# A megakernel's second attention: its folded values made behind the experts instead of in front of them

## The chip, the cores and the metric

One core of a Trainium2 chip runs the whole program. The metric is device microseconds of that core from start to end of one launch; the number given for a kernel is the median of several runs.

## What is computed

Four layers, each an attention over a context of 77 rows and a feed-forward part, on x of 16 batches x 128 tokens x 128 columns, all float32. What matters here is the end of the first layer and the start of the second:

```python
x = x + _L0_xattn_ref(_layernorm(x, axis=-1), ctx_768, ...)
x = x + _L0_ffn_ref(_layernorm(x, axis=-1), ...)      # 8 experts, top 2, capacity 320 rows each
x = x + _L1_xattn_ref(_layernorm(x, axis=-1), ctx_768, ...)   # 16 heads of 64, Wo folded into Wv
...
    k = encoder_hidden_states @ Wk
    v = encoder_hidden_states @ Wv
    ...
    out = out.transpose(0, 2, 1, 3).reshape(B, S, H * Dh)
    out = out @ Wo + bo
```

Since `out @ Wo` is a sum over heads of probabilities x (v_h @ Wo_h), the kernel makes for each of the 1232 context rows and each head the product u = ctx @ (Wv_h @ Wo_h) + bo/16 once, 2048 floats a row, and the attention then weighs these rows directly. They depend on the context and the weights alone, not on x.

## The kernel before, in words

Five engines each run one instruction list (a block function each: sync, gpsimd, tensor, scalar, vector), and semaphores tie them together. Each list is in order, so an instruction that waits holds up all behind it on its engine.

The order of TensorE (`pe`) from the end of the first attention on is: `prepare_m(1)` and `pe_route` (the router's logits), four small transposes, `make_t(0, 1)`, `pe_rank` (places of the tokens in the experts' rows), `make_t(1, H)` (the second attention's folded keys, 48 banks, L905, into `T_all`), `prepare_g(1)` (Wv and Wo folded per head: transposes L876, products L884), `value_chunk(c)` for c = 0 to 9 (L892, four banks of 512 columns a chunk, each bank two matmul instructions), the transposes of the experts' rows (L1309, 20 tiles in 5 banks), the loop over 8 experts (`hidden` L1319, `outputs` L1332), a wait for all experts (L1344), `narrow_kv(ATT[2])` (the third attention's keys and values, L1249 and L1253), and `pe_attention(ATT[1])`, which begins with `merge` (L953: the two gathered, scaled expert rows of a token are added in PSUM).

All of these up to the experts and `narrow_kv` share a ring of four PSUM banks, the helper class `Turns`: TensorE `claim`s and `fill`s banks in its order, ScalarE `take`s and `empty`s them in the same order. So ScalarE's list has the same stages in the same order. Its part of `value_chunk` (L1441) copies four banks into `u_rows[c % 2]` (the tiles RV and RM), and then issues the store of the chunk, 1 MB, to `u` in HBM (L1438); before a chunk's first copy it waits until the store of two chunks before has landed (`rows_free`, L1431). Its part of `prepare_g` holds L1425 as well. Ahead of `narrow_kv` it waits for all ten stores (L1703), since the copies go into RM; behind it come a table load (L1501) and `scale_rows` (L1498).

`STAGE_END` (L447 to L454) lists how many banks of the ring are done at the end of each stage; other engines wait on `emptied` by it.

The experts' input comes this way: VectorE's `route` writes the places; GpSimd's `scatter` (L763) issues 32 indirect DMAs of 128 rows each from XN to `rows` in HBM and waits for all; SyncE waits for all (L550) and loads the rows back in three pieces of 4, 8 and 8 tiles (L552) into RA; the transposes L1309 wait for these pieces. The experts' output goes through `o0` (VectorE, L2141 and L2143) and two stores an expert from GpSimd (L807, L808) to `outs`. GpSimd then runs `pool_attention(ATT[1], RT[0])`, which gathers (L789) from `outs` into a ring of four tiles `got`; the first four gathers wait only for the stores, the fifth and sixth for the first token tile's `combine` (L1889, VectorE), and so on.

SyncE's order behind L552 is: b2's load, the experts' weights, `load_u` for three batches of the second attention (L518, L520; it waits for the experts' last `hidden` and for the chunk stores 0 and 1), the loads of the next feed-forward part's weights (L577 to L579), a wait for the end of `narrow_kv` (stage "kv2", L581), 24 small moves of `v_rows` (L583), and `load_u` for the other 13 batches.

Tiles that the stages share: RH holds `GT` (the folded weights, read by L892) and later `hT0` (the experts' hidden values); RP holds `wvT`, `bufT` (the experts' transposed rows) and `u_keys`; RM holds the chunks, and `kT_all`.

Of the kernel before, what the change touches and what calls it, by code (L numbers as in the profile page):

```python
# [29 lines left out]
CAP_ROWS = E * CAP  # L30
# [27 lines left out]
UCHUNKS = -(-UROWS // P)  # L58
# [123 lines left out]
def build(nc, A, out, last_layer=8):  # L182
    ctx = ExitStack()
    with ctx:
# [262 lines left out]
        STAGE_END, filled_n = {}, 0  # L447
        for name, n, layer in (("ct", 4, 1), ("m0", 8, 1), ("g0", 6, 1), ("u0", 4, 1), ("t0", 48, 1),
                               ("u1", 4, 1), ("small", 2, 1), ("m1", 8, 3), ("xn0", 4, 2),
                               ("narrow2", 4, 1), ("t1", 48, 3), ("g1", 6, 3), ("u_all", 4 * UCHUNKS, 3), ("rows", CAP_ROWS // 512, 2), ("kv2", 7, 5), ("mlp1", 3, 4), ("xn1", 4, 4),  # L450
                               ("kv3", 7, 7), ("nat2", NAT_FIRST, 6), ("xn2", 4, 6), ("nat2_rest", 18 - NAT_FIRST, 6), ("xn3", 4, 8)):
            if last_layer >= layer:
                filled_n += n
            STAGE_END[name] = filled_n  # L454
# [383 lines left out]
        def _(pe):  # L838
# [30 lines left out]
            def prepare_g(n):  # L869

                pe.wait_ge(loaded[f"wvo{n}"], 32)
                for half in range(2):
                    b = st.claim()
                    for i in range(4):
                        j = 4 * half + i
                        last = tp(b[:, i * C:(i + 1) * C], wv[:, j * P:(j + 1) * P], ident[0:C, 0:C])  # L876
                    st.fill(last)
                st.settle()
                for q in range(4):
                    b = st.claim()  # L880
                    for i in range(4):
                        h = 8 * (q // 2) + 2 * i + q % 2
                        at = 64 * (h % 2)
                        last = mm(b[0:C, i * D:(i + 1) * D], wvT[at:at + 64, h // 2, :], wo[at:at + 64, h // 2, :],  # L884
                                  start=True, stop=True)
                    st.fill(last)
                st.settle()
# [7 lines left out]
            def value_chunk(c):  # L895
                for j in range(4):
                    b = st.claim()
                    st.fill(value_part(b, c, j))
# [383 lines left out]
            if last_layer >= 2:  # L1282
                pe_route(RT[0], 0)

                pe.wait_ge(loaded["narrow2"], 16 * 7)
                for src in (got[0], got[1]):
                    b = st.claim()
                    st.fill(tp(b[:, 0:P], src[:, :], ident[:, :]))
                for src in (got[2], got[3]):
                    b = st.claim()  # L1290
                    st.fill(tp(b[0:C, 0:P], src[:, 0:C], ident[:, :]))
                st.settle()

                if last_layer >= 3:
                    make_t(0, 1)
                pe_rank(RT[0])
                if last_layer >= 3:
                    make_t(1, H)
                    prepare_g(1)
                    for c in range(UCHUNKS):  # L1300
                        value_chunk(c)

                for q in range(RT[0].tiles // 4):
                    for i, (t0, _) in enumerate(ROW_PIECES):
                        if 4 * q == t0:
                            pe.wait_ge(rows_loaded[i], 16)
                    b = st.claim()
                    for i in range(4):
                        last = tp(b[:, i * P:(i + 1) * P], rows0[:, 4 * q + i, :], ident[:, :])  # L1309
                    st.fill(last)  # L1310
                st.settle()

                def hidden(it, s):
                    e = 2 * it + s
                    pe.wait_ge(w1_loaded[s], 16 * (it + 1))
                    for f in range(4):
                        if not isinstance(e, int) or e > 0:
                            pe.wait_ge(h0_ready, 4 * e + f - 3)
                        mm(bank[f][:, 0:CAP], w1s[s][:, f * P:(f + 1) * P], bufT[:, ds(e * CAP, CAP)],  # L1319
                           start=True, stop=True).then_inc(h0_psum, 1)  # L1320

                def outputs(it, s):
                    e = 2 * it + s
                    pe.wait_ge(w2_loaded[s], 16 * (it + 1))
                    pe.wait_ge(h0_ready, 4 * e + 4)
                    if not isinstance(e, int) or e >= 2:
                        pe.wait_ge(o0_ready, e - 1)
                    ob = bank[4 + s]
                    for q in range(3):
                        n = min(P, CAP - q * P)  # L1330
                        for f in range(4):
                            last = mm(ob[0:n, q * D:(q + 1) * D], hT0[s][:, f, q * P:q * P + n], w2s[s][:, f, :],  # L1332
                                      start=(f == 0), stop=(f == 3))
                    last.then_inc(o0_psum, 1)
                hidden(0, 0)
                hidden(0, 1)
                outputs(0, 0)
                with pe.Fori(1, E // 2) as it:
                    hidden(it, 0)
                    outputs(it - 1, 1)  # L1340
                    hidden(it, 1)
                    outputs(it, 0)
                outputs(E // 2 - 1, 1)
                pe.wait_ge(o0_ready, E)  # L1344
            if last_layer >= 5:
                narrow_kv(ATT[2])
            if last_layer >= 3:
# [53 lines left out]
        def _(act):  # L1401
# [3 lines left out]
            def copy(o, i):  # L1405
                return a(o, i, ACT.Copy)  # L1406
# [13 lines left out]
            def prepare_g(n):  # L1420
                for half in range(2):
                    b = st.take()
                    st.empty(copy(wvT[:, 4 * half:4 * half + 4, :], b[:, 0:4 * C].rearrange("p (j c) -> p j c", j=4)))
                act.wait_ge(loaded["rowsof"], 16 * 5)
                a(GT[C:C + 1, :, :], spread(bo_rows[n][C:C + 1, :].rearrange("c (o d) -> c o d", o=1), 1, H), ACT.Copy, scale=1.0 / H)  # L1425
                for q in range(4):
                    b = st.take()
                    heads = GT[0:C, 8 * (q // 2):8 * (q // 2) + 8, :].rearrange("c (i two) d -> c i two d", two=2)
                    st.empty(copy(heads[:, :, q % 2, :], b[0:C, :].rearrange("p (j d) -> p j d", j=4)))
# [238 lines left out]
            if last_layer >= 2:  # L1668
                act_route(RT[0])
                b = st.take()  # L1670
                st.empty(copy(nwq[0][:, :], b[:, 0:P]))
                b = st.take()
                st.empty(copy(nwo[0][:, :], b[:, 0:P]))
                for half in range(2):
                    b = st.take()
                    v = b[0:C, 0:P].rearrange("c (h e) -> c h e", e=16)
                    copy(nwk[0][0:C, half * 64:half * 64 + 64].rearrange("c (h e) -> c h e", e=8), v[:, :, 0:8])
                    st.empty(copy(nwv[0][0:C, half * 64:half * 64 + 64].rearrange("c (h e) -> c h e", e=8), v[:, :, 8:16]))
                if last_layer >= 3:
                    make_t()  # L1680
                    prepare_g(1)
                    for n in range(UCHUNKS):
                        value_chunk(1, n)
                for q in range(RT[0].tiles // 4):
                    b = st.take()
                    st.empty(copy(bufT[:, q * 512:(q + 1) * 512], b[:, :]))
                act.preload_act_table(ACT.Gelu)

                def bend0(it, s):
                    e = 2 * it + s  # L1690
                    for f in range(4):
                        act.wait_ge(h0_psum, 4 * e + f + 1)
                        if f == 0 and (not isinstance(e, int) or e >= 2):
                            act.wait_ge(o0_psum, e - 1)
                        a(hT0[s][:, f, :], bank[f][:, 0:CAP], ACT.Gelu, bias=b1c[:, ds(4 * e + f, 1)]).then_inc(h0_ready, 1)
                bend0(0, 0)
                bend0(0, 1)
                with act.Fori(1, E // 2) as it:
                    bend0(it, 0)
                    bend0(it, 1)  # L1700
            if last_layer >= 5:
                for i in range(2):
                    act.wait_ge(u_stored[i], 16 * UCHUNKS)  # L1703
                narrow_kv(ATT[2])
# [496 lines left out]
```

## Time and profile before

| what | us |
|---|---|
| median of 3 runs | 1167.65 |
| lowest and highest | 1161.4, 1173.79 |
| the profiled execution, own time | 1176.05 |
| its span | 1174.3 |
| PE, DVE, ACT, POOL busy in it | 927.2, 567.4, 467.2, 348.9 |
| mean granted TensorE clock, as a share of full | 0.889 |

The span is the time from the first to the last instruction that the profiler kept. Engines: PE is TensorE's matmul (also a transpose), PEld its weight load, DVE is VectorE, ACT is ScalarE, POOL is GpSimd, SPq, ACTq and POOLq the DMA-issuing instructions of these engines. Times in rows count from the span's start. "PEclk" is the granted clock: 1.00 is 2.4 GHz, 0.50 is 1.2 GHz.

### The profile page before, as it was taken

The numbers are of one execution on the slowest core, as the hardware profiler recorded it, in microseconds if no ns is written. First come the engines' busy times: TensorE is split into PE (matmuls) and PEld (weight loads), VectorE is DVE, ScalarE is ACT, GpSimd is POOL, SyncE is SP. The second block draws the span as 40 slices with busy tenths as digits, with TensorE's granted clock in tenths as the row PEclk, the third lists the DMA queues.
The fourth block names the chain that finished last, engine by engine and source line by source line (L and its number), as shares of the span: only waits on it lengthen the run. The fifth ranks groups of instructions, "written<-read, shape, count | busy, mean of one in ns | idle before, by whom it ended". The sixth has DMA issues, their size and how long they took to land.

```text
span 1174.3 us, 16913 instructions
## 1 busy us (share of the span) xinstructions
PE 927.2 (79%) x5265; PEld 670.0 (57%) x5266; DVE 567.4 (48%) x1683; ACT 467.2 (40%) x1024; POOL 348.9 (30%) x441
## 2 busy tenths in 40 slices
PE   5989998898995678867789936949894788966870
PEld 4546676653584566654578825726663577844440
DVE  2236566600013676765677734013334788664331
ACT  4755544474633343333256614312331345521220
POOL 5012233073024554240023210731224443005125
PEclk8999999898997798998889976969997689979895
DMA  7634542116544142220000004311111100001112
GB/s 240 208 106 148 175 141 65 37 48 243 220 141 112 40 105 75 75 70 1 1 1 2 1 20 152 134 45 49 45 48 39 26 14 10 1 1 43 47 43 74
DMA packets 90270, 89.39 MB, mean 76 GB/s; under 512 B 10168, under 2 KB 77500, under 8 KB 87740
## 3 DMA queue, kind: packets, MB, share of 16 engines
q1 hardware_dynamic: 76675, 45.94, 13.4%
q0 software_dynamic: 9104, 21.25, 5.9%
q10 hardware_dynamic: 4424, 21.34, 4.8%
q8 instruction: 39, 0.64, 0.3%
q14 instruction: 28, 0.22, 0.1%
HBM read 50.01 MB, written 37.22 MB: 74 GB/s over the span
## 4 chain that ended last, share of the span: by engine, by line
PE 60%; DVE 13%; POOL 7%; ACT 6%; issue 6%; DMA 4%; ACTq 2%; SPq 1%; POOLq 0%; DVEq 0%
PE psum L892 6%; PE psum L905 6%; PE psum L1189 6%; PE psum L1050 5%; PE psum L965 5%; PE psum L921 4%; POOL rows L769 4%; PE psum L1206 4%; PE psum L1037 3%; PE psum L942 2%; PE psum L1197 2%; PE psum L1332 2%; POOL got L789 2%; PE psum L1025 2%; ACTq L1724 2%
## 5 line engine op out<-in xcount | busy, mean ns | idle before, releaser
L700 POOL TENSOR_TENSOR PN<-RA,rs_w 128x616 f32<-128x616 f32 x64 | 80.1, 1254 | 208.6 <-DVE rs_w L1877 208.3
L1406 ACT ACTIVATE RH<-psum 128x384 f32<-128x384 f32 (+6 forms) x236 | 103.1, 478 | 94.3 <-PE psum L1037 43.6
L769 POOL DMA_INDIRECT rows<-XN,to_row x80 | 77.0, 962 | 128.0 <-DVE texp L2042 104.6
L2104 DVE COPY RH<-psum 128x512 f32<-128x512 f32 (+1 forms) x62 | 37.0, 597 | 110.3 <-PE psum L1197 110.2
L921 PE MATMUL psum<-R,xnT 128*128 128x308 f32 x256 | 83.1, 464 | 8.5 <-DVE RA L1870 5.9
L892 PE MATMUL psum<-RH,CT 97*128 97x512 f32 (+1 forms) x160 | 83.0, 650 | 7.3 <-ACT RH L1406 3.5
L1050 PE MATMUL psum<-RH,R 128*72 128x128 f32 x640 | 84.4, 282 | 0.0
L1876 DVE TENSOR_REDUCE rs<-RA 128x8 f32<-128x616 f32 x64 | 50.4, 787 | 66.6 <-ACT RA L1467 66.6
L1406 ACT ACTIVATE R<-psum 128x385 f32<-128x385 f32 (+2 forms) x114 | 59.6, 528 | 49.1 <-issue 19.7
L796 POOL DMA_DIRECT2D outs<-row_out x62 | 33.6, 541 | 148.1 <-DVE row_out L2111 148.1
L1050 PEld LDWEIGHTS psum<-RH,R 128*72 128x72 f32 x640 | 77.0, 151 | 0.0
L1189 PE MATMUL psum<-R,mxT 128*128 x124 | 71.8, 663 | 6.7 <-DVE RH L2097 2.5
L727 POOL TENSOR_TENSOR R<-v_rows,rowmask 128x320 f32<-128x320 f32 x32 | 23.4, 735 | 168.7 <-PE psum L1050 151.5
L905 PE MATMUL psum<-CT,RM 96*128 96x385 f32 (+1 forms) x192 | 69.2, 521 | 1.7 <-ACT nwv L1406 1.7
L965 PEld LDWEIGHTS psum<-RP,RH 128*128 128x128 f32 x448 | 58.6, 205 | 19.5 <-issue 18.5
L921 PEld LDWEIGHTS psum<-R,xnT 128*128 128x128 f32 x256 | 50.5, 209 | 31.1 <-issue 18.2
L1868 DVE TENSOR_REDUCE mx<-psum 128x8 f32<-128x616 f32 x64 | 49.8, 778 | 35.4 <-PE psum L921 35.0
L965 PE MATMUL psum<-RP,RH 128*128 128x128 f32 x448 | 60.2, 290 | 8.4 <-issue 8.4
L1806 DVE TENSOR_REDUCE mx<-psum 128x8 f32<-128x616 f32 x64 | 50.8, 793 | 19.7 <-PE psum L1025 19.5
L1406 ACT ACTIVATE xnT<-psum 128x128 f32<-128x128 f32 x64 | 17.8, 280 | 105.0 <-PE psum L942 79.0
L1539 ACT ACTIVATE RA<-RA 128x616 f32<-128x616 f32 x64 | 45.7, 715 | 32.9 <-DVE RA L1808 32.2
L1206 PE MATMUL psum<-R,RH 128*128 x408 | 57.3, 279 | 1.3 <-DVE row_out L2111 1.2
(275 smaller groups left out, 1846.2 us busy)
## 6 DMA issues: line engine op xcount, KB each, us to landing
RP<-u SPq DMA_DIRECT2D x32, 576.0 KB, 4.2
u<-RV ACTq DMA_DIRECT2D x10, 1024.0 KB, 4.2
u<-RM ACTq DMA_DIRECT2D x8, 1024.0 KB, 4.9
RW<-in_L_ffn_w_dram SPq DMA_DIRECT2D x16, 256.0 KB, 3.0
R<-in_L_ffn_experts_w_dram SPq DMA_DIRECT2D x16, 256.0 KB, 3.1
outs<-row_out POOLq DMA_DIRECT2D x62, 64.0 KB, 1.8
rows<-zero_tile POOLq DMA_DIRECT2D x1, 2560.0 KB, 20.9
R<-in_L_ffn_Wl_ND2H_dram SPq DMA_DIRECT2D x1, 2048.0 KB, 9.7
```

Source lines behind the costliest of these rows:

```text
L700: g.tensor_tensor(by_key, z, spread(rs, 2, NK), ALU.mult).then_inc(pn_ready, 1)
L769: g.indirect_dma_start(R.rows[:, :], bass.IndirectOffsetOnAxis(ap=to_row[k][:, t:t + 1], axis=0), XN[:, t * D:(t + 1) * D], None).then_inc ...
L892: return mm(out_of[0:rows, :], CT[0:C + 1, c * P:c * P + rows], RH[0:C + 1, j * 512:(j + 1) * 512], start=True, stop=True)
L905: st.fill(mm(b[:, 0:(b1 - b0) * NK], MT[:, h, :], CT[0:C, b0 * NK:b1 * NK], start=True, stop=True))
L921: last = mm(bank[u][:, 0:QW], xnT[b % 2][:, :], T_all[:, b * KW + u * QW:b * KW + (u + 1) * QW], start=True, stop=True)
L965: last = mm(WY_BANK[:, 0:D], PTw[g][0:rows, k * P:(k + 1) * P], u_keys[i % URING][0:rows, ch * D:(ch + 1) * D], start=(ch == 0), stop=(ch ...
L1050: last = mm(bank[7][0:VW, half * P:(half + 1) * P], vbd_chunk(b, ch), PTn[g][:, i * P:(i + 1) * P], start=(ch % PER_HALF == 0), stop=(ch % ...
L1189: mm(h_bank[s % 2][0][:, :], mxT[s % 2][:, :], r.w1[:, ds(e * 512, 512)], start=True, stop=True).then_inc(m1_psum, 1)
L1206: last = mm(out_b[:, 0:D], hidT[s % 2][:, j, :], r.w2[:, ds(e * w + j * P, P)], start=(j == 0), stop=(j == nj - 1))
L1406: return a(o, i, ACT.Copy)
L1806: c.link(v.tensor_reduce(m, src, AX.X, ALU.max))
L1876: c.link(v.tensor_reduce(rs16[:, at], z, AX.X, ALU.add))
```

## The change

TensorE's and ScalarE's parts of `prepare_g(1)` and of the ten chunks are taken out from behind `make_t` and put behind the experts (on TensorE behind the wait L1344, on ScalarE behind the experts' loop), ahead of `narrow_kv`. The table `STAGE_END` follows that order. SyncE's, GpSimd's and VectorE's lists are as before.

```diff
-                               ("narrow2", 4, 1), ("t1", 48, 3), ("g1", 6, 3), ("u_all", 4 * UCHUNKS, 3), ("rows", CAP_ROWS // 512, 2), ("kv2", 7, 5), ...
+                               ("narrow2", 4, 1), ("t1", 48, 3), ("rows", CAP_ROWS // 512, 2), ("g1", 6, 3), ("u_all", 4 * UCHUNKS, 3), ("kv2", 7, 5), ...
...
                     make_t(1, H)
-                    prepare_g(1)
-                    for c in range(UCHUNKS):
-                        value_chunk(c)
...
                 outputs(E // 2 - 1, 1)
                 pe.wait_ge(o0_ready, E)
+            if last_layer >= 3:
+                prepare_g(1)
+                for c in range(UCHUNKS):
+                    value_chunk(c)
             if last_layer >= 5:
                 narrow_kv(ATT[2])
...
                     make_t()
-                    prepare_g(1)
-                    for n in range(UCHUNKS):
-                        value_chunk(1, n)
...
                     bend0(it, 0)
                     bend0(it, 1)
+            if last_layer >= 3:
+                prepare_g(1)
+                for n in range(UCHUNKS):
+                    value_chunk(1, n)
             if last_layer >= 5:
                 for i in range(2):
                     act.wait_ge(u_stored[i], 16 * UCHUNKS)
```

## Rows read from the trace of the kernel before

**Rows 1.** The page: the chain that ended last, by engine.
```profile
PE 60%; DVE 13%; POOL 7%; ACT 6%; issue 6%; DMA 4%; ACTq 2%; SPq 1%; POOLq 0%; DVEq 0%
```
**Rows 2.** Timeline of PE: start us, us, engine, line, operation, count, [idle before <-releaser].
```profile
227.64 31.37 PE L905 MATMUL psum<-CT,RM 96*128 96x462 f32 x90
...
265.91 24.00 PE L892 MATMUL psum<-RH,CT 97*128 97x512 f32 x48 [0.68 <-ACT RH L1406]
292.46 15.70 PE L892 MATMUL psum<-RH,CT 97*128 97x512 f32 x32 [2.55 <-ACT RM L1406]
308.00 2.18 PE L1309 MATMUL psum<-ident,RA 128*128 128x128 f32 x17
...
311.80 4.58 PE L1319 MATMUL psum<-RP,RW 128*128 128x320 f32 x16 [1.30 <-ACT RP L1406]
...
354.08 2.34 PE L1249 MATMUL psum<-CT,nwk 97*128 97x462 f32 x6 [0.95 <-DVE RA L2143]
...
364.74 1.19 PE L953 MATMUL psum<-got,ident 128*128 128x128 f32 x4 [4.82 <-ACT got L1498]
```
**Rows 3.** Timeline of POOL: first and last of 32 scatters, first and fifth gather.
```profile
236.96 1.11 POOL L769 DMA_INDIRECT rows<-XN,to_row  x1 [34.21 <-DVE texp L2042]
...
276.27 0.96 POOL L769 DMA_INDIRECT rows<-XN,to_row  x1 [0.30 <-issue]
...
360.25 0.99 POOL L789 DMA_INDIRECT got<-outs,from_row  x1 [4.30 <-DMA outs<-RA]
...
366.59 0.95 POOL L789 DMA_INDIRECT got<-outs,from_row  x1 [1.57 <-DVE X L1889]
```
**Rows 4.** What SyncE's queue waited for, 255 to 370 us: in total, times, longest.
```profile
SPq L550 <- DMA rows<-XN,to_row: 68.1, 1, 68.1
```
**Rows 5.** Timeline of SP: the three loads of the experts' rows.
```profile
281.02 2.74 SPq L552 DMA_DIRECT2D RA<-rows  x3
```
**Rows 6.** DMA issues, 200 to 420 us: count, KB each, median us to landing.
```profile
RP<-u SPq DMA_DIRECT2D x6, 576.0 KB, 4.6
...
u<-RM ACTq DMA_DIRECT2D x1, 640.0 KB, 4.2
rows<-XN,to_row POOLq DMA_INDIRECT x32, 2.2
RA<-in_L_ffn_b_dram SPq DMA_DIRECT2D x1, 512.0 KB, 3.7
```
**Rows 7.** Timeline of PE near the start: one chunk at each clock.
```profile
23.70 6.77 PE L892 MATMUL psum<-RH,CT 97*128 97x512 f32 x8 [2.82 <-ACT RH L1406]
...
64.21 3.70 PE L892 MATMUL psum<-RH,CT 97*128 97x512 f32 x8 [0.58 <-ACT R L1406]
```
**Rows 8.** Windows of 1 us: length, busy PE PEld DVE ACT POOL, PEclk, DMA, GB/s.
```profile
261.00:262.00 1.00, 0.90 (x11) 0.90 (x12) 0.00 (x0) 0.98 (x2) 0.88 (x1) 1.00 0.17 66
262.00:263.00 1.00, 1.00 (x13) 1.00 (x10) 0.00 (x0) 0.99 (x2) 0.69 (x2) 0.51 0.17 66
```
**Rows 9.** Timeline of ACT: a late store, last chunk, and `narrow_kv` to table load.
```profile
291.81 2.06 ACT L1406 ACTIVATE RM<-psum 128x512 f32<-128x512 f32 x4 [4.21 <-DMA u<-RM]
...
308.82 0.33 ACTq L1438 DMA_DIRECT2D u<-RM  x1
...
355.25 1.05 ACT L1406 ACTIVATE RM<-psum 128x462 f32<-128x462 f32 x2 [7.27 <-PE psum L1249]
...
359.95 0.59 ACT L1406 ACTIVATE RH<-psum 77x512 f32<-77x512 f32 x1 [0.28 <-PE psum L1253]
360.56 1.28 ACT L1501 ACT_TABLE_LOAD   x1
...
382.69 1.26 ACT L1498 ACTIVATE got<-got,rc_gate 128x128 f32<-128x128 f32 x4
```
**Rows 10.** Timeline of DVE: the last expert's output, the first `combine`.
```profile
353.75 0.28 DVE L2143 TENSOR_TENSOR RA<-psum,RA 64x128 f32<-64x128 f32 x1
366.04 0.29 DVE L1889 TENSOR_TENSOR X<-X,psum 128x128 f32<-128x128 f32 x1 [12.01 <-PE psum L953]
```

More of the change, by code:

```diff
@@ L449, in build @@
                                ("u1", 4, 1), ("small", 2, 1), ("m1", 8, 3), ("xn0", 4, 2),
-                               ("narrow2", 4, 1), ("t1", 48, 3), ("g1", 6, 3), ("u_all", 4 * UCHUNKS, 3), ("rows", CAP_ROWS // 512, 2), ("kv2", 7, 5), ("mlp1", 3, 4), ("xn1", 4, 4),
+                               ("narrow2", 4, 1), ("t1", 48, 3), ("rows", CAP_ROWS // 512, 2), ("g1", 6, 3), ("u_all", 4 * UCHUNKS, 3), ("kv2", 7, 5), ("mlp1", 3, 4), ("xn1", 4, 4),
                                ("kv3", 7, 7), ("nat2", NAT_FIRST, 6), ("xn2", 4, 6), ("nat2_rest", 18 - NAT_FIRST, 6), ("xn3", 4, 8)):
```

## The prediction

> **What bounds the kernel now.** I read the page's chain of work first: TensorE holds 60% of it [rows 1], so work moved within TensorE's order matters only where it fills or opens a gap on that engine. Then TensorE's timeline over the stretch that the change reorders [rows 2]. The reader should see one nearly solid run: the folded keys (L905) end at 227.64 + 31.37 = 259.0, `prepare_g` and the chunks run from there to 308.0, the row transposes (L1309) begin at 308.0, the experts at 311.80, `narrow_kv` at 354.08. Its largest gap is 2.55 us, ahead of the second L892 row.
>
> Then I asked what the block that is moved stood beside. GpSimd's scatters go from 236.96 to 276.27 + 0.96 = 277.2, 32 of them, one each 1.27 us [rows 3]. SyncE waits for them to land (68.1 us in one wait [rows 4]) and issues the loads of the experts' rows at 281.02 [rows 5]. So TensorE finished the keys 22 us before the experts' rows could even be asked for, and 49.0 us of values (259.0 to 308.0) lay over that time. Nothing else in TensorE's order stands there. Last I read the other edge, from the last expert's output on VectorE (353.75 + 0.28 = 354.03) to the first `combine` (366.04) [rows 10]: 12.0 us in which outputs are stored, gathered, scaled and merged, with TensorE idle 4.82 us of it [rows 2].
>
> **The change part by part.** No instruction is added or removed on TensorE, ScalarE or a queue. What changes is what waits for what.
>
> *The values leave the place in front of the experts.* TensorE comes to L1309 at 259.0 and must wait for the scatter. The scatter's pace is GpSimd's own (its rows are 1.27 us apart with and without chunk stores beside them), its start hangs on VectorE's routing, and neither moves. The last scatter would land by the median of all 32, 2.2 us from issue [rows 6]: 276.27 + 2.2 = 278.5. In the trace SyncE went on at 281.0, with chunk stores in the DMA engines; that is the upper bound. I take 278.5, since no chunk store is in flight then. The third row load starts some 1.3 us behind the first and holds 1 MB/2; a load of the same 512 KB (b2) landed in 3.7 us [rows 6]: 278.5 + 1.3 + 3.7 = 283.5. The last two of the five banks remain, 2/5 of the 3.8 us that all five took (308.0 to 311.8) = 1.5 us, and some 1 us more at the low clock: the experts start at 286.0. Ends: 284.5 with no clock loss and loads some quicker, 288.0 with the trace's 281.0. Had the rows been there, they would have started at 311.8 - 49.0 = 262.8. The gap costs 286.0 - 262.8 = **+23.2 us** (21.7 to 25.2).
>
> *The clock.* A TensorE that was nearly idle for 24 us starts the experts at the low level. In the trace even the short waits of `prepare_g` let the granted clock go from 1.00 to 0.51 [rows 8], that is from 2.4 to 1.2 GHz. A chunk took 6.77 us at the low and 3.70 us at the high level [rows 7], 3.07 us lost over a cold start of 7 us. I take **+2.5 us**, near that row, since the transposes use up a part; ends 0 and 3.5.
>
> *The block at its new place.* `prepare_g` and ten chunks took 49.0 us, with a cold first chunk and with the rows' 1.3 MB in the same DMA engines: one wait for a store of 4.21 us on ScalarE [rows 9], 2.55 us of it idle on TensorE. At the new place it follows equally short waits, so I expect the same cold start. The rows' loads are gone from beside it, and in their place come the three `load_u` (3 x 616 KB = 1.85 MB) and the next weights' loads (0.59 MB), which SyncE issues as soon as the first two chunks are stored; both were beside the experts' end before. 2.4 MB stand in place of 1.3 MB, and the stores' 10.1 MB are the same. The extra 1.1 MB would cost 3.7 us at the some 300 GB/s that a chunk of 1 MB each 3.4 us needs, if nothing overlapped. I take **+1 us**, as loads and stores overlapped in part in the trace; ends -4 (no wait and a warm start) and +6.
>
> *`narrow_kv` behind the last store.* ScalarE waits for all stores ahead of its copies (L1703). Before, they were 40 us old. Now the last store is issued 0.66 us behind the last value matmul (308.16 to 308.82 [rows 2, 9]) and lands in 4.2 us [rows 6]: ScalarE's first copy starts 4.9 us behind it. Its seven copies (1.05 us for the first two, 0.59 for a later one [rows 9], so about 4.0 us) alternate at the end with TensorE's last three fills through the ring of four banks, which makes the end 8.7 us. Before, the stage took 360.54 - 354.08 = 6.5 us from first matmul to last copy [rows 2, 9]. **+2 us**; ends 1 and 4. Behind ScalarE's wait on its list stand the table load and the scaling, which wait with it; behind TensorE stands the first merge. SyncE's `v_rows` moves and the later `load_u` hang on the same stage and shift with it, in the same distance from the attention.
>
> *What the move gives.* The stores to `outs` and the first four gathers need only the experts. They now lie beside the 49 us of values and are off the path. What ends the wait for the first merge is then ScalarE: the table load ended at 360.56 + 1.28 = 361.84, call it Z. Before, the fifth gather was issued at 366.59 = Z + 4.75 [rows 3]. Now: two scalings (half of the 1.26 us for four [rows 9]) 0.6, a merge 1.2 [rows 2], a combine 0.3 and some 0.5 of semaphores, Z + 2.6. The gathers behind it are paced by GpSimd as before: **-2.1 us**; ends 0 and -4.8, the latter all of TensorE's idle time ahead of the first merge. The Trainium skill's page "DMA: Bandwidth & Descriptors", section "Rules for kernel authors", says that a DMA is to be issued early, computed over, and waited for late. It favours this edge and speaks against the other, where the change takes the computing out from between scatter and wait; with the same section's page giving a fixed part of about 2.0 us for a DMA, two of them in a row (store, gather) would make the gain an estimated 4.0 us and the median of the forecast 1192 us. That trace and rule differ here is because `narrow_kv` already covered most of the chain.
>
> **The sum.** 23.2 + 2.5 + 1 + 2 - 2.1 = +26.6 us. From the profiled execution's 1176.05 us that is 1202.7. That execution was 8.4 us above the median of the runs, 1167.65, so for the median I forecast 1167.65 + 26.6 = 1194.3, **1194 us**, 2.3% slower. Its own ends: low 21.7 + 0 - 4 + 1 - 4.8 = +13.9, high 25.2 + 3.5 + 6 + 4 - 0 = +38.7.
>
> **The rivals.** *A, the DMA engines bind the values at the new place.* Loads of `u`, of the weights and small gathers share the engines with the stores, and the two chunk buffers leave little slack. For it: the 4.21 us wait when 1.3 MB came between [rows 9]. Against it: the late chunks ran without such waits, and the loads are few. Price: 2.4 MB at 300 GB/s unoverlapped is 8 us in place of the 1.3 MB's part of 4.5, and the clock falls in the wait (3.07 us [rows 7]): +7 us, 1201 us. The same page's section "Issuing engines are not separate DMA queues" says that transfers of several issuing engines share the 16 DMA engines and interleave; by it this rival has its ground.
>
> *B, faster or even: the start of the second attention opens.* It is the one place where the change takes work off the path, and the stretch from the end of `narrow_kv` on is thin on TensorE (4.82 us idle, then merges that wait for gathers). If the early gathers let the whole ring of gathers run ahead, not four, it would give back up to the 26 us. Point from which it decides: a gain above the 28.7 us of the losses. Against it: `got` has four tiles, and the fifth gather waits for the first combine, so the gain is bounded by the 4.8 us above. With a gain of 28 the time would be 1167 us.
>
> *C, the gap is smaller than I think*: the scatter's DMAs land earlier and rows flow in at once, the block runs warm and without a wait. That is my own low end: +14 us, 1182 us.
>
> **How the numbers follow.** Two runs of one kernel here differ by up to 12 us (1161.4 to 1173.79), so about 1%, 11.7 us, is what a measurement tells from no change. Forecast 0.76, A 0.12, C 0.08, B 0.04. Predicted is the forecast's 1194. The range takes in C and A and some of the scatter between runs: 1182 to 1206. Slower by over 1% (above 1179.3) takes the forecast, A and nearly all of C: 0.94. Within 1%: a part of C and of B, 0.04. Faster by over 1%: 0.02.
>
> **What would show it in the profile after.** A gap on TensorE of 22 to 25 us from 259 on, with L1309 released by a DMA `RA<-rows`; the row loads issued near 278.5; the first L1319 near 286; the granted clock at 0.50 at its start; L876 near 332 (the experts' 42.3 us and the cold part); the `u` stores and L518 in one stretch; copies L1406 of `kT_all` behind a wait for `u<-RM`; the first gathers over 40 us ahead of the first merge. Wrong would be: TensorE busy between 260 and 280, values that take over 55 us, or a first weighing of the second attention less than 20 us later than before.

## The result and the profile after

The changed kernel took 1199.72 us (median of 4 runs, 1197.94 to 1199.97), beside 1170.72 us for the kernel before on the same chip (4 runs, 1161.4 to 1176.74): the ratio is 1.0243, with a 95% interval of 1.0177 to 1.0308. It is slower, by 29 us in the medians; whether by more than 2% the interval leaves open. The two profiled executions, 1199.56 and 1176.05 us, are 23.5 us apart, since that of before was one of its longer runs. So what is read below from the two profiles adds up to less than the distance of the medians. The forecast was 1194 us, 2.3% slower, with a range of 1182 to 1206.

TensorE's timeline of the changed kernel over the stretch that [rows 2] showed before. The columns are as there; L1306 are now the row transposes, L1316 and L1329 the experts, and the code below them has moved by a few lines.

```profile
227.47 31.24 PE L905 MATMUL psum<-CT,RM 96*128 96x462 f32 x90
281.22 1.08 PE L1306 MATMUL psum<-ident,RA 128*128 128x128 f32 x4 [22.50 <-issue]
283.11 3.69 PE L1306 MATMUL psum<-ident,RA 128*128 128x128 f32 x16 [0.81 <-DMA RA<-rows]
287.49 6.93 PE L1316 MATMUL psum<-RP,RW 128*128 128x320 f32 x16 [0.69 <-ACT RP L1407]
...
332.09 0.88 PE L876 MATMUL psum<-ident,wv 96*128 96x96 f32 x8 [0.95 <-DVE RA L2145]
333.60 2.67 PE L884 MATMUL psum<-wo,RP 64*96 64x128 f32 x32 [0.63 <-ACT RP L1407]
337.60 17.76 PE L892 MATMUL psum<-RH,CT 97*128 97x512 f32 x40 [1.32 <-ACT RH L1407]
356.08 3.70 PE L892 MATMUL psum<-RH,CT 97*128 97x512 f32 x8 [0.72 <-ACT RV L1407]
360.75 3.70 PE L892 MATMUL psum<-RH,CT 97*128 97x512 f32 x8 [0.97 <-ACT RM L1407]
365.87 10.57 PE L892 MATMUL psum<-RH,CT 97*128 97x512 f32 x24 [1.42 <-ACT RV L1407]
376.28 2.24 PE L1249 MATMUL psum<-CT,nwk 97*128 97x462 f32 x6
378.35 1.03 PE L1253 MATMUL psum<-nwv,CT 97*77 97x128 f32 x8
382.00 5.40 PE L1253 MATMUL psum<-nwv,CT 97*77 97x128 f32 x24 [2.61 <-ACT RM L1407]
390.18 1.20 PE L953 MATMUL psum<-got,ident 128*128 128x128 f32 x4 [2.78 <-ACT got L1499]
```

The reader should see one gap of 22.50 us where before there was none, in which TensorE only waits for the scatter and for the first rows behind it; the first experts at 6.93 us where [rows 2] had 4.58; the chunks with three waits of 0.72, 0.97 and 1.42 us for a free buffer; and a wait of 2.61 us in `narrow_kv` with its last fills at 5.40 us.

GpSimd's timeline tells the same edge from the other side. The last scatter is issued when it was [rows 3], and four gathers now run 54 us ahead of the first merge:

```profile
276.06 0.96 POOL L769 DMA_INDIRECT rows<-XN,to_row  x1 [0.30 <-issue]
...
336.09 0.99 POOL L789 DMA_INDIRECT got<-outs,from_row  x1 [2.13 <-DMA outs<-RA]
...
392.04 0.94 POOL L789 DMA_INDIRECT got<-outs,from_row  x1 [51.17 <-DVE X L1891]
```

The chain that ended last in the changed kernel, in order of time, goes through all 32 scatters (236.74 to 276.06), where before it held TensorE's keys, `prepare_g` and values; its next pieces are the landing of the last scatter and of the rows. The first scatter and the end of that chain:

```profile
236.74 1.11 POOL rows L769
...
274.80 0.96 POOL rows L769
276.06 2.22 DMA rows<-XN,to_row
278.76 4.31 DMA RA<-rows
283.11 3.71 PE psum L1306 x16
```

ScalarE's timeline at the end of the values, as [rows 9]:

```profile
377.10 0.33 ACTq L1439 DMA_DIRECT2D u<-RM  x1
381.39 1.32 ACT L1407 ACTIVATE RM<-psum 128x462 f32<-128x462 f32 x3 [4.32 <-DMA u<-RM]
...
388.05 1.28 ACT L1502 ACT_TABLE_LOAD   x1
```

The ledger, each term from the rows of both kernels, beside the forecast:

| step | before | after | moved by | forecast (ends) |
|---|---|---|---|---|
| experts start, less the block that stood in front | 262.8 | 287.5 | +24.7 | +23.2 (21.7, 25.2) |
| experts to their last output | 42.3 | 44.6 | +2.3 | +2.5 (0, 3.5) |
| `prepare_g` and ten chunks | 49.0 | 44.2 | -4.8 | +1 (-4, 6) |
| `narrow_kv`, first matmul to table load | 6.5 | 11.8 | +5.3 | +2 (1, 4) |
| table load's end to the fifth gather | 4.75 | 2.7 | -2.0 | -2.1 (-4.8, 0) |
| sum, at the fifth gather | 366.59 | 392.04 | +25.5 | +26.6 |

In the rest of the kernel nothing is changed. The start of the next weights' transposes went from 522.8 to 546.4 (23.6 us), the end from 1174.3 to 1197.8 (23.5 us).

### The profile page after: what moved, and what is told of

It is laid out like the page before. It is cut to its first block, busy times and chain, and to the rows that moved or that the text cites. A ratio compares the mean times of both kernels' runs of the same rounds, so it can differ in the third digit from the quotient of the medians.

```text
span 1197.8 us, 16913 instructions
## 1 busy us (share of the span) xinstructions
PE 925.8 (77%) x5265; PEld 669.1 (56%) x5266; DVE 566.7 (47%) x1683; ACT 466.3 (39%) x1024; POOL 349.1 (29%) x441
## 4 chain that ended last, share of the span: by engine, by line
PE 55%; DVE 14%; POOL 9%; issue 7%; ACT 7%; DMA 5%; ACTq 2%; SPq 1%; POOLq 0%; DVEq 0%
POOL rows L769 6%; PE psum L1189 5%; PE psum L1050 5%; PE psum L892 5%; PE psum L965 4%; PE psum L921 4%; PE psum L1206 4%; PE psum L1037 3%; PE psum L905 3%; PE psum L942 2%; PE psum L1197 2%; PE psum L1329 2%; PE psum L1316 2%; POOL got L789 2%; PE psum L1025 2%
## 5 line engine op out<-in xcount | busy, mean ns | idle before, releaser
L892 PE MATMUL psum<-RH,CT 97*128 97x512 f32 (+1 forms) x160 | 78.7, 616 | 7.5 <-ACT RH L1407 3.0
L789 POOL DMA_INDIRECT got<-outs,from_row x48 | 45.9, 956 | 75.6 <-DVE X L1891 60.1
```

The costliest lines, as they stand in the source:

```text
L789: g.indirect_dma_start(got[s][:, :], None, R.outs[0:R.total, :], bass.IndirectOffsetOnAxis(ap=from_row[k][:, t:t + 1], axis=0)).then_inc(g ...
L892: return mm(out_of[0:rows, :], CT[0:C + 1, c * P:c * P + rows], RH[0:C + 1, j * 512:(j + 1) * 512], start=True, stop=True)
```

## The experiments

My theory: the loss is the wait for the scatter, which the values covered, as long as its count times GpSimd's pace says; all else are small terms. The rival: the values are slower in their new place, by stores and loads in one stretch. The times of one set were taken on one chip; "before" is the kernel before there.

**The rows early, in the changed kernel (a_rows_early) and in the one before (b_rows_early).** The same edit in both:

```diff
-                sp.wait_ge(scattered, RT[0].scatter0 + 16 * NB * RT[0].k)
+                sp.wait_ge(routed, 1)
...
-                    sp.dma_start(rows0[:, t0:t1, :], rows_d[0][t0 * P:t1 * P, :]...
+                    sp.dma_start(rows0[:, t0:t1, :], rows_d[1][t0 * P:t1 * P, :]...
```

> The changed kernel, but SyncE loads the experts' input from another, zeroed buffer as soon as the routing is done, instead of from the scattered rows after the scatter has landed; the scatter itself still runs. So the experts compute on zeros (the output of the first experts is left out of the result). Theory (the loss is the wait for the scatter): TensorE has no gap between the folded keys at 259 and the row transposes, the experts start near 262.5 and at the high clock, and the run is the changed kernel's less 24.9 us of gap and less 2.3 us of cold start, 1172 us, within 3 us of the kernel before. Rival (the values are slower behind the experts, by stores and loads in one stretch): the run stays within 8 us of the changed kernel's 1200 us.

> The kernel before with the same early load from the zeroed buffer (the experts compute on zeros). Theory: the scatter was hidden already, so nothing of the 24.9 us is to be had here; only the 2.55 us wait of TensorE and the cold stretch behind it go, because the row loads no longer lie between the chunk stores: 2 to 5 us faster than before. Rival: the scatter was on the path of the kernel before too, and the run is faster by 10 us or more.

Measured: a_rows_early 1170.86 us (10 runs) against 1170.07 for before, ratio 1.0008 (0.9984 to 1.0032). The whole loss is gone. TensorE's timeline of a_rows_early has the 22.5 us gap no more:

```profile
226.32 31.25 PE L905 MATMUL psum<-CT,RM 96*128 96x462 f32 x90
258.16 2.40 PE L1306 MATMUL psum<-ident,RA 128*128 128x128 f32 x20 [0.59 <-ACT R L1407]
261.46 4.57 PE L1316 MATMUL psum<-RP,RW 128*128 128x320 f32 x16 [0.90 <-ACT RP L1407]
```

The block is still behind the experts, with the same waits for stores, so the rival's price is not what was lost. That the experts compute on zeros did not make them quicker: from 261.46 to `prepare_g` at 303.70 they took 42.2 us, as before.

b_rows_early took 1168.39 us (10 runs), ratio 0.9988 (0.9960 to 1.0017): the median is 1.7 us lower, which cannot be told from none (4.7 us less to 2.0 us more), so the 2 to 5 us that I expected are not shown in the time. In its trace the chunks run as one piece,

```profile
265.86 34.88 PE L892 MATMUL psum<-RH,CT 97*128 97x512 f32 x80 [0.68 <-ACT RH L1406]
```

and the experts start at 304.38 in place of 311.80 [rows 2], 7.4 us earlier. Of these, 4.2 us are the wait of 2.55 us and the cold stretch behind it, which went as expected. The other 3.1 us have nothing to do with the edit. In the profile of the kernel before, the first six chunks took 24.00 us [rows 2], beside 20.87 us in split6 below, where they stand in the same place. The clock was still low in the first chunk, ahead of the first row load at 281.02 [rows 5], and in b_rows_early it was not (columns as [rows 8]; before, then b_rows_early):

```profile
270.00:272.00 2.00, 2.00 (x3) 0.67 (x2) 0.00 (x0) 0.89 (x2) 1.70 (x2) 0.50 0.17 66
```

```profile
270.00:272.00 2.00, 2.00 (x6) 0.80 (x6) 0.00 (x0) 1.39 (x3) 1.70 (x2) 1.00 0.57 229
```

So the profile of before holds a first chunk that is 3.1 us slower than in the three other traces with the chunks in that place (b_rows_early, split6, split8). The rival wanted a gain of 10 us or more, and it is out: the scatter itself was not on the path of the kernel before.

**Half of the scatter (a_half_scatter).** On the changed kernel:

```diff
-                    for k in range(R.k):
+                    for k in range(R.k if R.n else 1):
                         g.indirect_dma_start(R.rows[:, :], ...
```

with the counts that others wait for made smaller by the same 16 scatters.

> The changed kernel with 16 of the 32 scatters of the first experts: each token is sent to its first expert alone (the second choices' rows are missing from the experts' input). Theory (the gap is the scatter's count times GpSimd's pace): the scatter is 16 x 1.26 = 20.2 us shorter, the row loads are issued near 258 in place of 278.4, TensorE's gap shrinks from 22.5 us to 2 to 4 us, and the run is 20 us faster than the changed kernel, 1177 us. Rival (the gap hangs on something else in the wait, such as the landing of the last scatter or the loads): the gap shrinks by less than 10 us.

Measured: 1178.48 us (10 runs) against 1171.32 for before in this set, 1.0074 (1.0042 to 1.0105); the changed kernel had 1.0243 and 1.0192 in the two sets in which it ran, so some 14 to 20 us of the loss are gone. TensorE's gap in its timeline:

```profile
259.98 0.73 PE L1306 MATMUL psum<-ident,RA 128*128 128x128 f32 x4 [2.47 <-issue]
261.67 3.81 PE L1306 MATMUL psum<-ident,RA 128*128 128x128 f32 x16 [0.95 <-DMA RA<-rows]
266.17 6.75 PE L1316 MATMUL psum<-RP,RW 128*128 128x320 f32 x16 [0.69 <-ACT RP L1407]
```

22.50 - 2.47 = 20.0 us less gap for 16 scatters of 1.26 us, 20.2 us. The dose and the effect agree.

**TensorE kept busy in the gap (a_warm).**

```diff
                     make_t(1, H)
+                    for _ in range(26):
+                        mm(bank[7][:, :], CT[0:C, 0:P], CT[0:C, 0:512], start=True, stop=True)
```

> The changed kernel with 26 extra value-sized matmuls of TensorE into a bank that nobody reads, right behind the folded keys, 26 x 0.86 us = 22 us, so that the wait for the scatter is filled and the clock does not fall. Theory: the experts' start moves from 287.5 to about 286, the experts take 42.3 us and not 44.6, and the run is 2 to 4 us faster than the changed kernel, 1196 us; the gap itself stays. Rival (an idle TensorE is worth more than its cold start, or the extra work is a cost): the same as the changed kernel or slower.

Measured: 1194.17 us (4 runs), ratio 1.0217 (1.0172 to 1.0261). Its timeline shows the effect cleanly: L1318, the same 16 matmuls as 6.93 us above, took 4.57 us.

```profile
257.68 22.58 PE L1300 MATMUL psum<-CT 96*128 96x512 f32 x52 [0.58 <-ACT R L1409]
...
283.21 1.09 PE L1308 MATMUL psum<-ident,RA 128*128 128x128 f32 x8 [0.58 <-DMA RA<-rows]
285.05 4.57 PE L1318 MATMUL psum<-RP,RW 128*128 128x320 f32 x16 [0.74 <-ACT RP L1409]
```

22 us of useless work in the place of an idle TensorE cost nothing, and gave back the cold start. Over the whole run the median's 2 to 5 us are inside the spread of four runs (1191.07 to 1201.47).

**The loads of u held back (a_u_late).**

```diff
                 sp.wait_ge(h0_psum, 4 * E)
+                for i in range(2):
+                    sp.wait_ge(u_stored[i], 16 * UCHUNKS)
                 for b in range(URING):
                     load_u(ATT[1], b)
```

> The changed kernel with SyncE's three loads of u and the next weights' loads held back until all ten chunks are stored. Theory: the 3.1 us of waits on TensorE in the values (0.72, 0.97, 1.42) and 2.2 to 3.1 us waits of ScalarE for a store go, values end 3 us earlier, the last store lands as before; the loads are needed only 35 us later, so nothing is late: 1197 us. Rival (the stores alone bind, or the loads are now late for the attention): 1200 us or slower.

Measured: 1199.02 us (4 runs), ratio 1.0232 (1.0206 to 1.0259). The timeline has the chunks in one piece, and the first merge at 386.57:

```profile
338.24 34.60 PE L894 MATMUL psum<-RH,CT 97*128 97x512 f32 x80 [1.32 <-ACT RH L1409]
372.67 2.24 PE L1251 MATMUL psum<-CT,nwk 97*128 97x462 f32 x6
...
386.57 1.19 PE L955 MATMUL psum<-got,ident 128*128 128x128 f32 x4 [2.78 <-ACT got L1501]
```

So loads beside the stores do cost the values: from first chunk to `narrow_kv` 34.4 us against 376.28 - 337.60 = 38.7 us. At the next weights' transposes the run was still 3.6 us ahead (542.8 against 546.4), and at the end it was not ahead at all (1197.9 against 1197.8). The windows from there to the end, of this run and then of the changed kernel (columns as [rows 8]):

```profile
542.80:1197.90 655.10, 492.12 (x3037) 360.93 (x3037) 329.12 (x1026) 215.46 (x497) 180.11 (x242) 0.84 0.12 36
```

```profile
546.40:1197.80 651.40, 481.18 (x3037) 354.20 (x3037) 328.82 (x1026) 215.65 (x497) 179.94 (x242) 0.86 0.12 36
```

The same 3037 matmuls took 10.9 us more of TensorE's time in a_u_late at a mean clock of 0.84 and not 0.86, with the busy times of DVE, ACT and POOL equal within 0.3 us. The 3.6 us were won where the edit was and lost in later stages, in which TensorE was slower. The mean clock over the whole run was low in all four runs of a_u_late, 0.873 to 0.880, beside 0.889 to 0.901 in the four of a_warm in the same set and 0.880 to 0.893 in eight runs of the changed kernel in two other sets. So the lower clock is not an accident of one profile; why this edit should bring it is not shown.

**The chunk buffers exchanged (a_flip).**

```diff
-                              u_rows[c % 2][0:rows, :]).then_inc(u_stored[c % 2], 16)
+                              u_rows[(c + n) % 2][0:rows, :]).then_inc(u_stored[c % 2], 16)
...
-                for i in range(2):
-                    act.wait_ge(u_stored[i], 16 * UCHUNKS)
+                act.wait_ge(u_stored[0], 16 * UCHUNKS)
```

> The changed kernel with the two chunk buffers exchanged in the second attention's chunks, so that the last chunk leaves from RV, and ScalarE waits ahead of narrow_kv for the stores from RM alone, the last of which is one chunk older. Theory (narrow_kv's 11.8 us instead of 6.5 us are the wait for the last store and the clock that falls in it): the 4.3 us wait of ScalarE and the 2.6 us gap of TensorE go, its last fills take 2.6 and not 5.4 us, and the run is 3 to 5 us faster than the changed kernel, 1195 us. Rival (narrow_kv is longer because its fills alternate with ScalarE's copies through four banks): within 1 us of the changed kernel in that stage.

Measured in the stage: `narrow_kv` without a gap, its last fills at full clock.

```profile
375.56 2.23 PE L1249 MATMUL psum<-CT,nwk 97*128 97x462 f32 x6
377.63 3.65 PE L1253 MATMUL psum<-nwv,CT 97*77 97x128 f32 x32
384.07 1.19 PE L953 MATMUL psum<-got,ident 128*128 128x128 f32 x4 [2.78 <-ACT got L1499]
```

From first matmul to table load 381.94 - 375.56 = 6.4 us, as before the change (6.5) and not 11.8. ScalarE's wait is down from 4.32 to 0.48 us. The rival is out. The time was 1196.02 us (4 runs), ratio 1.0206 (1.0143 to 1.0269); the changed kernel itself in the same set (after_again) had 1196.22 us, ratio 1.0192 (1.0125 to 1.0259). In the time nothing can be told.

> The changed kernel itself, unchanged, beside the other three of this set, to have its time on the same chip: 1.02 to 1.03 of the kernel before by both theories, 1197 to 1200 us.

**The gathers late (a_gather_late).**

```diff
             if last_layer >= 3:
+                pool.wait_ge(emptied, STAGE_END["kv2"])
                 pool_attention(ATT[1], RT[0])
```

> The changed kernel, but GpSimd holds the first gathers back until ScalarE has emptied the last bank of narrow_kv, so that they no longer lie beside the values. Theory (the gain of the move is the cover of the gathers, 2.0 us): the fifth gather is issued 2 us later behind the table load of ScalarE than in the changed kernel, 4.7 us as in the kernel before in place of 2.7 us, and the attention starts 2 us later; in the time this is hard to tell from 1198 us, 1200 us. Rival (the gathers have nothing to do with it): the same distance of 2.7 us.

Measured: the table load ended at 383.54 + 1.28 = 384.82, the fifth gather was issued at 390.02, 5.2 us behind it, not 2.7.

```profile
383.80 0.99 POOL L789 DMA_INDIRECT got<-outs,from_row  x1 [52.23 <-ACT RH L1408]
...
390.02 0.94 POOL L789 DMA_INDIRECT got<-outs,from_row  x1 [1.45 <-DVE X L1892]
```

So the cover of the gathers is worth 2.5 us, a little over the 2.0 of the ledger and near the forecast of 2.1. The whole took 1197.27 us (4 runs), 1.0250 (1.0203 to 1.0296).

**Both ends at once (split6, split8).** The rows say that only the chunks that cover the scatter have to be in front. The experts overwrite the folded weights in RH, so VectorE, idle then, copies them to XN as soon as the scatter has read that:

```diff
+                dve.wait_ge(scattered, RT[0].scatter0 + 16 * NB * RT[0].k)
+                v.tensor_copy(XN[0:C + 1, 0:WIDE], RH[0:C + 1, 0:WIDE]).then_inc(gt_kept, 1)
...
-                    for c in range(UCHUNKS):
+                    for c in range(SPLIT):
                         value_chunk(c)
...
                 pe.wait_ge(o0_ready, E)
+                for c in range(SPLIT, UCHUNKS):
+                    value_chunk(c, XN)
```

> Folded weights and chunks 0 to 5 in front of the experts as in the kernel before, chunks 6 to 9 behind them as in the changed one; the folded weights for these are copied by VectorE from RH to XN after the scatter, since the experts overwrite RH, and the buffers are exchanged as in a_flip. Theory (only the part of the values that covers the scatter has to stay in front): the six chunks end near 290, when the rows' loads land (288 to 293 in the trace of before), so no gap of 20 us opens, the gathers are covered, and the run is 0 to 5 us faster than the kernel before, 1168 us. Rival (any chunk behind the experts costs, by DMA or by clock): 1176 us or more.

> The same with chunks 0 to 7 in front and 8 and 9 behind. Theory: as split6, 0 to 5 us faster than the kernel before; the two chunks still cover the 5 us of stores and gathers that narrow_kv leaves open, and the rows' loads have landed for certain. Rival: 1176 us or more.

Measured: 1169.47 us (12 runs), ratio 0.9996 (0.9963 to 1.0028), and 1170.21 us (12 runs), ratio 0.9994 (0.9958 to 1.0030), against 1170.29 for before. The loss is gone with four of ten chunks behind the experts, so the place behind them is not what costs. Both kernels compute all that the kernel before does. split6's timeline:

```profile
264.05 20.87 PE L894 MATMUL psum<-RH,CT 97*128 97x512 f32 x48 [0.68 <-ACT RH L1410]
285.86 1.55 PE L1311 MATMUL psum<-ident,RA 128*128 128x128 f32 x12 [0.94 <-ACT RV L1410]
287.92 1.09 PE L1311 MATMUL psum<-ident,RA 128*128 128x128 f32 x8 [0.51 <-DMA RA<-rows]
...
356.48 1.19 PE L955 MATMUL psum<-got,ident 128*128 128x128 f32 x4 [2.78 <-ACT got L1502]
```

The first merge is 8.3 us earlier than in [rows 2] (364.74), of which 2.0 us come from ahead of the stage (the folded keys ended at 257.02 and not 259.01) and 3.1 us are the slow first chunk of the profile of before. That leaves some 3.2 us to the split in this stage. In the time no gain is shown: 12 runs of split6 leave room for 4.3 us less to 3.3 us more. No version here beats both kernels.

## Why the prediction was right, and where its terms were off

*The gap.* Right in mechanism and size: 24.7 us for a forecast 23.2. The loads were issued at 278.35, as worked out (278.5); the last row transposes took 3.69 us for four banks at the low clock, since the third load had not landed alone: 16 of 20 tiles still waited at 283.11, and I had left only two banks for then. That is the 1.5 us. a_rows_early and a_half_scatter show that this wait is the cause.

*The clock at the experts' start.* 2.3 us for 2.5. a_warm removes it.

*The block at its new place.* Here the step failed, beyond its lower end and with the other sign: -4.8 us for a forecast of +1. I had said that `prepare_g` would let the clock fall again, as in [rows 8]. It did not: L884 took 2.67 us, not 4.13 as before, and the first chunks ran at 0.86 us a bank. The block behind the experts has L884 at 2.67 us in all eight traces, and the block in front of them 4.13 to 4.29 us in all four, with waits of about the same length in both places (0.6 to 1.0 us ahead of L876, 0.63 ahead of L884). Why the clock falls in one place and not in the other stays open. What did come was the second half of the step, the loads beside the stores: 3.1 us of waits, which a_u_late takes away (38.7 to 34.4 us). The account of the two profiles is this. Gone are 1.5 us at L884, 3.1 us of slow first chunk, the wait of 2.55 us and 1.7 us of slow stretch behind it (15.70 us for 32 matmuls that took 14.00 in split6), 8.9 us in all; new are the 4.3 us that a_u_late takes away. The 3.1 us, though, are missing from three other traces with the block in front. Without them the step would be -1.7 us, inside the stated ends though still not +1, and the loss would be nearer to the 29 us of the medians. By the Trainium skill, page "DMA: Bandwidth & Descriptors", section "Issuing engines are not separate DMA queues", the loads of one engine interleave with the stores of another; the trace agrees, with store waits of up to 3.06 us on ScalarE within the chunks, where a_u_late has at most 1.57.

*`narrow_kv` behind the last store.* Right in kind and too small: +5.3 us for +2, beyond the upper end of 4. The wait was there (4.32 us for a forecast 4.2 us from issue to landing). What I had left out is that TensorE's idle time in it (2.61 us) let the clock fall, so that its last fills took 5.40 us. The same fills behind the same wait took 4.51 us in after_again and 2.85 in a_gather_late, in which the clock held, so this part of the price changes from run to run. ScalarE's copies, for which I had put 4.0 us, waited for these fills and took 6.6 (381.39 to 388.03). a_flip shows the whole term gone.

*The gathers.* -2.0 us for -2.1; a_gather_late gives 2.5 back. The rule that I quoted of the Trainium skill (the same page, "Rules for kernel authors": issue early, compute, wait late) holds in kind on both edges. My estimate of 4.0 us, from the fixed part of about 2.0 us for a DMA on that page of the Trainium skill, was about twice what the rows show. The measured durations differ from it too, and they decide: in the chain of the kernel before, the last store to `outs` took 4.00 us to land and a gather 2.62. Most of that chain lay beside `narrow_kv` already.

*The rivals.* A had its waits (3.1 us on TensorE) but not its price; the block was shorter than before all the same. Its 7 us also stand in place of the step's 1 us and not on top of it, so its own terms give 1200 us, not 1201. B was bounded as said, by the ring of four `got` tiles: the fifth gather waited 51.17 us for the first combine. C did not come.

The two steps that missed, -5.8 and +3.3 us against their terms, largely cancelled. That is luck: the sum at the fifth gather (25.5 for 26.6) looks better than its parts. The median's distance, 29.0 us in the first set and 25.9 in the second, holds the rest: runs of one kernel here differ by some 10 us. The clock that a run gets is a likely cause. Of the 23 runs of the kernel before in the set of a_flip and the splits, the six shortest (up to 1167.97 us) had mean clocks of 0.890 to 0.900, the six longest (from 1176.28 us) 0.882 to 0.887. In the 19 runs in the set of a_rows_early the tie is weaker (1173.66 us at 0.896), and no run here sets the clock and nothing else.

## What to carry to other kernels

Before a block is moved in an in-order engine's list, ask what it stands beside that the engine itself does not do: here 49 us of values covered the second half of a 40 us chain of scatters that GpSimd issues one at a time, and the price of moving them was the rest of that chain, which the rows of the kernel before gave to within 1.5 us. Where a block can be cut, move only what the far side can cover. And a wait of 2 to 3 us on TensorE is worth its own length and, at times, as much again in a slower clock behind it.

## What the runs showed of the hardware that I had not expected

Two executions with the same instructions up to that point left the same gap at different clocks. The changed kernel's windows of the first experts, then those of a_gather_late (columns as [rows 8]):

```profile
284.00:287.00 3.00, 2.81 (x14) 2.25 (x12) 0.00 (x0) 1.95 (x4) 0.00 (x0) 0.50 0.02 5
287.00:290.00 3.00, 2.51 (x5) 1.72 (x6) 0.00 (x0) 2.25 (x3) 0.00 (x0) 0.50 0.45 160
290.00:294.00 4.00, 4.00 (x12) 2.63 (x12) 0.00 (x0) 2.72 (x6) 0.00 (x0) 0.72 0.17 62
```

```profile
284.00:287.00 3.00, 2.75 (x14) 2.11 (x12) 0.00 (x0) 1.94 (x4) 0.00 (x0) 0.61 0.04 10
287.00:290.00 3.00, 2.54 (x10) 1.83 (x11) 0.00 (x0) 2.97 (x6) 0.00 (x0) 1.00 0.48 153
290.00:294.00 4.00, 4.00 (x26) 3.32 (x25) 0.00 (x0) 2.56 (x6) 0.00 (x0) 1.00 0.27 82
```

The first 16 expert matmuls took 6.93 us in one and 4.57 us in the other, after gaps of 22.50 and 22.29 us. Nor does it take a gap of 22 us: in a_half_scatter, behind a gap of 2.47 us, they took 6.75 us, and in split6, behind waits of 0.94, 0.51 and 1.18 us, 6.27. A cold start at this place is therefore anything from 0 to some 2.4 us, not a fixed price. Many such restarts in one kernel could make the spread of one program's runs, 1161 to 1177 us; the clocks of the 23 runs above agree with that, and it is argued and not shown. With that spread, edits that shorten their own stage by 3 to 8 us (a_u_late, b_rows_early, the splits) are plain in the trace and can't be told in the medians.
